# A chunk's row product two chunks behind its marks, with deeper rings for exponents and masked weights

## The chip, the cores and the metric

One core of one Trainium2 chip. The metric is the device time of one execution in microseconds (us). Engines: PE is TensorE, DVE is VectorE, ACT is ScalarE, POOL is GpSimd, SP is SyncE, which issues DMAs here.

## The reference

A small audio tower on 16 images `x` [750, 64], in float32. A strided depthwise convolution with normalisation over the image gives h [375, 64]; then four residual blocks follow: softmax attention with 8 heads, the key-value block below, a Taylor-expanded linear attention, and a mixture of 16 experts with the top 2 of each row. Cut to the block around the change:

```python
q = (x @ Wq).reshape(b, n, HEADS, DIM) * DIM ** (-0.5)
kv_scores, indices = _pk(x, Wq_pk, pk_keys)   # per row and head: the best 16 of 64 x 64 key pairs, softmax over them
k = jnp.einsum('bnhk,bnhkd->bnhd', kv_scores, keys_table[ind])
v = jnp.einsum('bnhk,bnhkd->bnhd', kv_scores, values_table[ind])
sim = jnp.einsum('bihd,bjhd->bhij', q, k)     # causal softmax attention follows, then @ Wo
```

For six of the eight heads the kernel gathers the 16 chosen rows of the table from memory. For the other two (HD = 2) it reads the whole table of 4096 rows and multiplies it with weights that are zero but at the chosen pairs.

## The kernel before, in words

**Four images at a time.** `run` (L298) makes 19 iterations: three to fill, 13 in a loop (`Fori`), three to drain. In the loop's iteration one image is in its back part (key-value attention, Taylor attention, experts), one in its mid part (table rows for the key-value block), one in its keyed part (choice of the best keys, all on DVE, cut into pieces) and one in its front part (convolution, first attention, key scores). The mid part runs for 16 images.

**Slots.** The back and front parts are the frame. Between their steps stand slots, calls of `fill()`, 90 in an iteration of the loop. `plan` (L61) deals the 64 chunks, 18 gathered sums and 3 x 38 key pieces evenly out to the slots; chunks come one at a time, in 64 of the 90 slots. Each engine's program calls `fill()` at its own places, in the same order and with the same plan, so what stands in slot s of one engine stands in slot s of the others. The engines are held together by semaphores alone; each one's instructions run in program order, and a waiting instruction holds up all that stand behind it on its engine.

**A chunk** is 128 rows of the dense table for one of the two heads (CHUNKS = 32 per head, STEPS = 64). Its steps, with the rings between them:

- `chunk_scores` (L534, PE): two bf16 matmuls (L539, L540) put the sum of the pair's scores into an act_bank (three of them, shared in turn with all else that ACT takes from PE).
- `chunk_exp` (L927, ACT; the copy's line is L900): exp into `expS`, a ring of E_RING = 3; it waits until the mask that read the buffer before is through (d_drained).
- `chunk_marks` (L544, PE): one bf16 matmul (L549) puts marks of the chosen pairs into a d_bank (two of them); it waits until the mask of two chunks before is through (d_drained).
- `chunk_mask` (L1173, DVE): `Wt = (mark > 16.5) * expS` (L1180) into a ring of W_RING = 2; it waits for marks, exponent, and the product that read the buffer before (t_done).
- `chunk_rows` (L552, PE): waits for its table load and for its mask (d_drained), then one float32 matmul, recorded as two (L569), adds table rows times `Wt` to `acc_bank`.

After 32 chunks `head_out` on DVE (L1183) scales `acc_bank` into `X` (L1189), and PE's next head waits for that (acc_drained).

**Who does what in the slot of chunk c**: PE (`chunk`, L572): scores(c+2), marks(c+1), rows(c). ACT (L934): exp(c+2). DVE (L1192): mask(c+1). At the start of the mid part `open_heads` does what lies ahead of chunk 0: on PE (L503) transposes of marks and split scores, then scores 0 and 1 and marks 0; on ACT (L916) their copies and exponents 0 and 1; on DVE mask 0 is made in the slot of chunk 0. On ACT, behind `open_heads` comes `ffn_attention` (L1032), whose first step copies the gathered values (L1035).

**Table loads**: SP (`stream`, L360) loads two chunks' rows, 128 KB, into one of four buffers each time that two products are through (t_done).

**Gathers**: POOL issues 288 indirect DMAs per image (L446), eight for each half sum, into a ring of four (`rows`). It waits for PE's gathered sum (`gathered_sum`, L590, matmuls L606) to free an entry.

**The frame's steps that are named below.** `units` (L639): for each of 24 tile-head pairs PE makes scores (L647, L649), DVE their maximum (L1476), ACT the exponent (L987), PE transposes (L657) and multiplies with the values (L666), with a slot in each unit. `taylor_attention` (L758): DVE normalises queries and keys, ACT giving the root, and makes the products phi; PE waits for phi_ready ahead of L772. `conv_stage` (L713): four slots, then PE waits for conv_ready, DVE's filter sums, ahead of L716, then three slots and a second wait ahead of L721. `key_scores` (L725): slot, wait for xn_ready (transposes, L498), slot, matmuls L733; on DVE the slot lies between the statistics (bn_aggr, L1456) and the reciprocal of the root that ACT gives (L908). Experts: L816, L828.

## Time and profile before

| | us |
|---|---|
| median of 3 runs | 7389.59 |
| lowest, highest | 7389.36, 7427.39 |
| profiled execution, its own time | 7434.9 |
| its span, first to last instruction | 7433.2 |
| mean granted TensorE clock | 0.726 of full |

The profile is of one execution. Its span is cut by the images: from 365 us on, an image takes 368 to 441 us, 440 to 441 us in the loop; the mid part's last image ends at 7257 us. A wait is given with the engine and line that waited, and behind the arrow the one that released it. DVEq is DVE's queue (a semaphore raised by DVE itself). A group's mean mixes both levels of TensorE's clock.

### The profile page before, as it was taken

How to read it: one execution, taken by the hardware profiler on the slowest of the kernel's cores; microseconds unless marked ns; L12 is line 12 of the kernel's file. 1: busy time of each engine (PE TensorE's matmuls, PEld its weight loads, DVE VectorE, ACT ScalarE, POOL GpSimd, SP SyncE). 2: the span in 40 equal slices, each digit the busy share in tenths (PEclk: the TensorE clock that was granted, in tenths of full speed). 3: DMA queues.
4: the chain of work that ended last, by engine and by line, in shares of the span. 5: the costliest groups of instructions: out<-in, count | busy, mean ns of one | idle time of the engine just before them, and what ended most of it. 6: DMA issues, size and time to landing. Idle time of an engine off the chain costs nothing.

```text
span 7433.2 us, 117218 instructions
## 1 busy us (share of the span) xinstructions
PE 5259.5 (71%) x29424; PEld 3408.2 (46%) x29424; DVE 3927.7 (53%) x17836; ACT 2203.4 (30%) x5626; POOL 4550.0 (61%) x4643
## 2 busy tenths in 40 slices
PE   5546868687676867767687676767777687775757
PEld 3324545445344544544445454444544455453535
DVE  3664564545555464664545556464664546555222
ACT  2212323232232323223232232323223232231312
POOL 0177666666766666666666765666666566767770
PEclk6576777777777777777777777777777767787775
DMA  0022212122221212122121221212222122222220
GB/s 17 13 60 62 54 52 55 51 55 54 56 57 51 56 51 57 52 55 54 51 54 54 57 54 50 55 50 57 54 54 56 49 53 55 58 57 61 64 64 3
DMA packets 235473, 385.12 MB, mean 52 GB/s; under 512 B 92561, under 2 KB 159698, under 8 KB 234773
## 3 DMA queue, kind: packets, MB, share of 16 engines
q0 software_dynamic: 147456, 302.28, 15.5%
q1 hardware_dynamic: 83022, 72.79, 3.4%
q8 instruction: 314, 5.14, 0.3%
q14 instruction: 385, 3.15, 0.1%
q10 hardware_dynamic: 4296, 1.74, 0.1%
HBM read 374.95 MB, written 1.54 MB: 51 GB/s over the span
## 4 chain that ended last, share of the span: by engine, by line
PE 43%; DVE 24%; POOL 14%; issue 12%; ACT 3%; DMA 1%; DVEq 1%; ACTq 0%; POOLq 0%
POOL rows L446 14%; PE acc_bank L569 5%; PE act_bank L647 4%; PE act_bank L606 3%; PE dve_bank L828 3%; PE dve_bank L666 3%; DVE top_at L1247 3%; PE act_bank L694 2%; PE act_bank L816 2%; DVE Wt L1180 2%; PE act_bank L657 2%; PE act_bank L539 2%; PE dve_bank L788 2%; DVE top L1242 2%; PE act_bank L540 2%
## 5 line engine op out<-in xcount | busy, mean ns | idle before, releaser
L446 POOL DMA_INDIRECT rows<-in_kv_table,index x4608 | 4538.1, 985 | 2701.1 <-issue 1361.2
L569 PE MATMUL acc_bank<-Wt,table 128*128 128x375 f32 x2048 | 1112.5, 634 | 320.6 <-DVE Wt L1180 256.8
L1180 DVE SCALAR_TENSOR_TENSOR Wt<-d_bank,expS 128x375 f32<-128x375 f32 x1024 | 558.1, 546 | 1364.4 <-PE d_bank L549 964.1
L606 PE MATMUL act_bank<-rows,octet_w 128*32 128x128 f32 x9216 | 445.3, 348 | 572.3 <-DMA rows<-in_kv_table,index 478.0
L987 ACT ACTIVATE probs<-act_bank,negmax 125x125 f32<-125x125 f32 (+2 forms) x768 | 360.5, 469 | 1595.5 <-DVE negmax L1476 1533.1
L1476 DVE TENSOR_REDUCE negmax<-act_bank 125x1 f32<-125x125 f32 (+2 forms) x768 | 317.1, 413 | 891.5 <-PE act_bank L649 865.8
L900 ACT ACTIVATE expS<-act_bank 128x375 f32<-128x375 f32 x1024 | 490.7, 483 | 910.9 <-PE act_bank L540 907.4
L647 PE MATMUL act_bank<-QKT 64*125 64x125 f32 (+2 forms) x1536 | 668.9, 524 | 89.9 <-ACT probs L987 64.5
L569 PEld LDWEIGHTS acc_bank<-Wt,table 128*128 128x128 f32 x2048 | 475.8, 251 | 467.0 <-issue 434.6
L606 PEld LDWEIGHTS act_bank<-rows,octet_w 128*32 128x32 f32 x9216 | 323.7, 138 | 702.4 <-issue 697.2
L666 PE MATMUL dve_bank<-Vbuf,probsT 125*125 125x64 f32 x3072 | 544.9, 312 | 2.1 <-issue 0.7
L666 PEld LDWEIGHTS dve_bank<-Vbuf,probsT 125*125 125x125 f32 x3072 | 531.8, 244 | 15.0 <-issue 6.8
L657 PE MATMUL act_bank<-ident,probs 125*125 125x125 f32 x1536 | 429.0, 369 | 151.2 <-ACT probsT L900 147.1
L647 PEld LDWEIGHTS act_bank<-QKT 64*125 64x125 f32 x1536 | 281.7, 229 | 447.6 <-issue 426.5
L539 PE MATMUL act_bank<-splitT,pair_of 128*128 128x375 bf16 x1024 | 407.2, 398 | 4.3 <-issue 2.3
L549 PE MATMUL d_bank<-gT,pickb 128*128 128x375 bf16 x1024 | 409.5, 400 | 0.0
L540 PE MATMUL act_bank<-splitT,part_of 112*128 112x375 bf16 x1024 | 408.5, 399 | 0.0
L657 PEld LDWEIGHTS act_bank<-ident,probs 125*125 125x125 f32 x1536 | 305.1, 246 | 175.7 <-issue 174.8
L900 ACT ACTIVATE KV<-act_bank 125x128 f32<-125x128 f32 x288 | 79.8, 277 | 874.8 <-PE act_bank L606 874.8
L1242 DVE MAX8 top<-scores 125x8 f32<-125x64 f32 x1536 | 228.7, 211 | 165.2 <-DVEq L1286 165.2
L1247 DVE FIND_INDEX8 top_at<-top,scores 125x8 uint32<-125x64 f32 x1536 | 307.5, 219 | 0.0
L900 ACT ACTIVATE probsT<-act_bank 125x125 f32<-125x125 f32 (+2 forms) x768 | 284.2, 370 | 33.5 <-PE act_bank L657 33.5
(280 smaller groups left out, 8008.9 us busy)
## 6 DMA issues: line engine op xcount, KB each, us to landing
rows<-in_kv_table,index POOLq DMA_INDIRECT x4608
table<-in_dense_table SPq DMA_DIRECT2D x516, 128.0 KB
xpad<-in_x SPq DMA_DIRECT2D x16, 187.5 KB, 3.2
out<-outb SPq DMA_DIRECT2D x16, 93.8 KB
W<-in_w ACTq DMA_DIRECT2D x2, 512.0 KB
Wq<-in_wq ACTq DMA_DIRECT2D x1, 128.0 KB
Wk<-in_wk ACTq DMA_DIRECT2D x1, 128.0 KB
Wv<-in_wv ACTq DMA_DIRECT2D x1, 128.0 KB
```

What stands on the lines that cost most here:

```text
L446: pool.indirect_dma_start(rows[:, n % RING, k, :], None, kv_table, bass.IndirectOffsetOnAxis(index[:, tile, at:at + 1], 0)).then_inc(lande ...
L539: pe.matmul(b[:, 0:T], pair_of[:, :], splitT[:, hd, 0, :], start=True, stop=False)
L540: exp_at.append(full("act", pe.matmul(b[:, 0:T], part_of[:, l % 8, :, :].rearrange("p s i -> p (s i)"), splitT[0:PARTS, hd, 1 + l // 8, :] ...
L549: pe.matmul(d_bank[c % D_BANKS][:, 0:T], pickb[:, l * 128:(l + 1) * 128], gT[:, hd, :], start=True, stop=True).then_inc(sems["d_filled"], 1)
L569: pe.matmul(acc_bank[:, 0:T], table[:, at["tab"], c % GROUP, :], Wt[:, c % W_RING, :], start=(l == 0), stop=(l == CHUNKS - 1)).then_inc(se ...
L606: ins = pe.matmul(b[p:p + 32, 0:2 * E], octet_w[:, n % 2, o // 4, 32 * (o % 4):32 * (o % 4 + 1)], rows[:, got % RING, k, :], start=(o % 4 ...
L647: pe.matmul(b[0:TP, 0:n], QT[p:p + E, g, tile * TP:n], KT[p:p + E, g, 0:n], start=True, stop=False)
L657: ins = pe.transpose(b[0:TP, columns(j)], probs[:, (u - 1) % 2, columns(j)], ident[0:TP, 0:TP])
L666: ins = pe.matmul(out_bank[0:TP, h * E:(h + 1) * E], probsT[:, (u - 2) % 2, columns(j)], V[:, j, h * E:(h + 1) * E], start=(j == 0), stop= ...
L900: act.activation(dst, src, func, scale=scale).then_inc(act_drained, 1)
L1180: dve.scalar_tensor_tensor(Wt[:, c % W_RING, :], d_bank[c % D_BANKS][:, 0:T], TOPK + 0.5, expS[:, c % E_RING, :], ALU.is_gt, ALU.mult).the ...
L1247: step(dve.max_index(dst[:, g, lot * 8:lot * 8 + 8], values[:, g, lot * 8:lot * 8 + 8], src(g)))
```

## The change

Both rings get one buffer more, and PE issues scores and marks one chunk further ahead of the product: in the slot of chunk c stand scores(c+3), marks(c+2), rows(c) on PE, exp(c+3) on ACT and mask(c+2) on DVE. What the last chunks' slots no longer hold, `open_heads` and DVE's first chunk hold more: scores 2, marks 1, exponent 2, mask 1. The two d_banks and three act_banks stay.

```diff
--- before.py
+++ after.py
@@ -41,7 +41,7 @@
 GROUP, TABS = 2, 4
 LOADS = STEPS // GROUP
 ACT_BANKS, DVE_BANKS, D_BANKS = 3, 2, 2
-E_RING, W_RING = 3, 2
+E_RING, W_RING = 4, 3
 NEXT_SCORES, NEXT_SCALE = 18, 24
 QUAD = 4
 PIECES, EXP_PIECE, TURN_PIECE = 38, 21, 35
@@ -523,7 +523,9 @@
                 opened_at.append(t.n["act_drained"])
                 chunk_scores(0)
                 chunk_scores(1)
+                chunk_scores(2)
                 chunk_marks(0)
+                chunk_marks(1)
 
             def head_scale(hd):
                 b = bank("act")
@@ -575,10 +577,10 @@
                     need("carried")
                 if l == NEXT_SCALE:
                     head_scale(hd)
+                if c + 3 < STEPS:
+                    chunk_scores(c + 3)
                 if c + 2 < STEPS:
-                    chunk_scores(c + 2)
-                if c + 1 < STEPS:
-                    chunk_marks(c + 1)
+                    chunk_marks(c + 2)
                 chunk_rows(c)
 
             def turn_weights(n):
@@ -923,6 +925,7 @@
                         copy_out(splitT[0:n, hd, part, :], take()[0:n, 0:T])
                 chunk_exp(0)
                 chunk_exp(1)
+                chunk_exp(2)
 
             def chunk_exp(c):
                 b = take()
@@ -935,8 +938,8 @@
                 hd, l = divmod(c, CHUNKS)
                 if l == NEXT_SCALE:
                     copy_out(scale_all[:, :], take()[:, 0:T])
-                if c + 2 < STEPS:
-                    chunk_exp(c + 2)
+                if c + 3 < STEPS:
+                    chunk_exp(c + 3)
                 t.raised("d_drained")
                 if l == 0:
                     t.raised("acc_drained")
@@ -1192,10 +1195,11 @@
             def chunk(c):
                 if c == 0:
                     chunk_mask(0)
+                    chunk_mask(1)
                 elif c % CHUNKS == 0:
                     head_out(c // CHUNKS - 1)
-                if c + 1 < STEPS:
-                    chunk_mask(c + 1)
+                if c + 2 < STEPS:
+                    chunk_mask(c + 2)
                 t.raised("t_done")
                 if c + 1 == STEPS:
                     head_out(HD - 1)
```

## Rows read from the trace of the kernel before

**Rows 1.** The page: busy shares of the engines, and the group of gathers.

```profile
PE 5259.5 (71%) x29424; PEld 3408.2 (46%) x29424; DVE 3927.7 (53%) x17836; ACT 2203.4 (30%) x5626; POOL 4550.0 (61%) x4643
...
L446 POOL DMA_INDIRECT rows<-in_kv_table,index x4608 | 4538.1, 985 | 2701.1 <-issue 1361.2
```

**Rows 2.** Waits, whole run: us in total, times, longest.

```profile
POOL rows L446 <- PE act_bank L606: 1153.8, 148, 142.5
DVE Wt L1180 <- PE d_bank L549: 964.1, 454, 23.7
...
PE acc_bank L569 <- DVE Wt L1180: 256.8, 100, 7.0
...
PE dve_bank L716 <- DVEq L1165: 179.3, 16, 40.7
...
PE dve_bank L772 <- DVEq L1165: 82.6, 15, 8.6
```

**Rows 3.** Windows: length, busy us (instructions) of PE, PEld, DVE, ACT, POOL; clock, DMA.

```profile
2948.70:3389.50 440.80, 323.02 (x1826) 210.50 (x1824) 243.84 (x1112) 136.27 (x349) 283.04 (x288) 0.73 0.20 53
...
6889.00:7257.00 368.00, 235.13 (x1523) 152.83 (x1522) 85.15 (x233) 98.79 (x244) 269.99 (x285) 0.76 0.24 64
```

**Rows 4.** Waits of one image, 2948.7 to 3389.5 us.

```profile
POOL rows L446 <- PE act_bank L606: 72.8, 10, 24.5
...
PE acc_bank L569 <- DVE Wt L1180: 16.2, 6, 6.5
```

**Rows 5.** Timeline of PE, Taylor stage: start, us, instruction, [idle before <- releaser].

```profile
3095.37 0.87 PE L569 MATMUL acc_bank<-Wt,table 128*128 128x375 f32 x2 [0.29 <-DVE Wt L1180]
...
3096.40 0.32 PE L549 MATMUL d_bank<-gT,pickb 128*128 128x375 bf16 x1
3102.59 1.59 PE L569 MATMUL acc_bank<-Wt,table 128*128 128x375 f32 x2 [5.87 <-DVE Wt L1180]
...
3104.33 1.93 PE L606 MATMUL act_bank<-rows,octet_w 128*32 128x128 f32 x32
3111.93 0.26 PE L772 MATMUL dve_bank<-V,Vbuf 125*73 125x9 f32 x1 [5.67 <-DVEq L1165]
```

**Rows 6.** Timeline of PE, behind the experts and in the convolution stage.

```profile
3208.85 0.87 PE L569 MATMUL acc_bank<-Wt,table 128*128 128x375 f32 x2 [1.14 <-DVE Wt L1180]
...
3212.20 1.17 PE L569 MATMUL acc_bank<-Wt,table 128*128 128x375 f32 x2 [2.00 <-DVE Wt L1180]
...
3220.77 1.59 PE L569 MATMUL acc_bank<-Wt,table 128*128 128x375 f32 x2 [6.46 <-DVE Wt L1180]
3231.68 0.34 PE L716 MATMUL dve_bank<-cmom,mean_of_c 64*64 64x2 f32 x2 [9.32 <-DVEq L1165]
```

**Rows 7.** Windows of DVE ahead of L772 and of L716: busy us, clock.

```profile
3096.70:3111.90 15.20, 14.18 (x83) 0.72 0.23 60
3199.00:3231.70 32.70, 29.27 (x71) 0.60 0.20 56
```

**Rows 8.** Waits of DVE, 3199 to 3231.7 us: its one wait for PE.

```profile
DVE Wt L1180 <- PE d_bank L549: 0.6, 1, 0.6
```

**Rows 9.** Timeline, head of the image.

```profile
2960.23 0.86 ACT L900 ACTIVATE expS<-act_bank 128x375 f32<-128x375 f32 x2
...
2960.97 1.17 ACT L1035 ACTIVATE Vbuf<-KV 125x1152 f32<-125x1152 f32 x1
...
2963.72 1.23 PE L748 MATMUL act_bank<-ident,X 64*125 64x64 f32 x6 [1.98 <-ACT QKT L900]
```

**Rows 10.** Timeline, first unit of the back attention.

```profile
2972.28 1.00 DVE L1180 SCALAR_TENSOR_TENSOR Wt<-d_bank,expS 128x375 f32<-128x375 f32 x2
...
2972.97 0.87 PE L569 MATMUL acc_bank<-Wt,table 128*128 128x375 f32 x2 [0.44 <-DVE Wt L1180]
```

**Rows 11.** Timeline, tail of the image before.

```profile
2940.99 0.30 ACT L908 ACTIVATE std<-bagg,eps_ln 125x3 f32<-125x3 f32 x1 [4.48 <-DVEq L1165]
2941.28 0.55 DVE L1180 SCALAR_TENSOR_TENSOR Wt<-d_bank,expS 128x375 f32<-128x375 f32 x1 [0.38 <-DVE bagg L1456]
...
2943.21 0.81 PE L498 MATMUL act_bank<-ident,xn 125*64 125x125 f32 x3 [1.73 <-DVEq L1165]
```

## The prediction

> **What bounds the kernel now.** I read the page's busy shares first. No engine is full: PE 71%, POOL 61%, DVE 53%, ACT 30% [rows 1]. So the bound changes from stage to stage, and a saved wait is worth only what the stage around it gives back. POOL's share understates it: one gather takes 985 ns and costs about 0.30 us of issue on top (1361.2 us over 4608) [rows 1], 1.28 us in all; 288 per image make 369 us. An image of the loop takes 440.8 us, and one with little other work (the last but one window) 368.0 us, which is the gathers' own time [rows 3].
>
> Next the waits of the whole run [rows 2]. The wait that the change aims at is "PE acc_bank L569 <- DVE Wt L1180": 256.8 us in 100 waits, 3.5% of the span. That is the ceiling of the gain. DVE waits 964.1 us for the marks (L549), but a mask is issued by DVE in the slot in which PE issues its marks, before and after, so the change leaves that coupling alone. POOL waits 1153.8 us for PE to free a ring entry.
>
> Then the same list for one image, 2948.7 to 3389.5 [rows 4]: six waits on L569, 16.2 us; POOL 72.8 us, which with 369 us of gathers is the image's 441 us. The image's time is thus the gathers plus the stretches in which POOL stands, and it falls only where the PE work that frees the ring comes earlier.
>
> Last the places of the six waits. Two stand in the Taylor stage (0.29 and 5.87 us), three behind the experts and in the convolution stage (1.14, 2.00 and 6.46 us), one at the first unit of the attention (0.44 us) [rows 5, 6, 10]. What the reader is to see there is the next PE instruction that waits for something else. After the 5.87 us, PE does one product and one gathered sum and then stands 5.67 us at L772, for phi_ready from DVE [rows 5]. After the 6.46 us it does one product and stands 9.32 us at L716, for conv_ready from DVE [rows 6]. DVE itself is busy for 14.18 of the 15.20 us ahead of L772 and for 29.27 of the 32.70 us ahead of L716 [rows 7], and in the longer one it waited 0.6 us for PE [rows 8]. So both stretches are DVE's; PE has time to spare in them.
>
> **The change, part by part.**
>
> *The wait of the row product.* In PE's order, chunk c is scores, marks, rows. Before: marks(c+1) waits for mask(c-1), rows(c) for mask(c), which DVE made one chunk earlier. After: marks(c+2) waits for mask(c) (two d_banks), which stands now two chunks earlier in DVE's order, and rows(c) finds it made. So the wait on L569 goes, and what is left of it stands on L549. What is late next: in the Taylor stage nothing holds PE at 3096.6; the product and the sum end some 3 us later, about 3099, and PE waits about 13 us at L772 in place of 5.67. In the convolution stage the three marks wait for masks that were made at the places of the masks one slot earlier: products at about 3208, 3209 and, after some 2 us of waiting on L549, 3212.5; then 18 us at L716 in place of 9.32. DVE's instructions stay in the same slots, so phi_ready and conv_ready come when they came. Gain taken: 0. Bounds: 0, and the whole 16.2 us per image if DVE did not cover it. Zero is nearer, as PE's following wait on DVE stands right behind each long stall, and DVE could win at most the 0.6 us that it waited.
>
> *The other rings.* exp(c+3) with four buffers waits for mask(c-1), as exp(c+2) with three did; mask(c+2) with three buffers waits for rows(c-1), as mask(c+1) with two did. Both stand in the slots where they stood. Cost 0. No instruction is added: 64 scores, marks, exponents, masks, products and 32 table loads per image as before. The SP queue's loads follow t_done of every second product; in two stages that comes some us earlier, and with DMA engines 20% busy over the image [rows 3] I cost that at nothing.
>
> *The head.* open_heads issues one more pair of scores and one more marks, ACT one more exponent. ACT is the path here: two exponents take 0.86 us, right behind them comes the copy of the values, and PE then stands 1.98 us for ACT's copies (L748) [rows 9]. So +0.43 us. PE's three more matmuls of 0.32 us [rows 5] lie under that wait.
>
> *The first unit.* DVE makes three masks in a row where it made two (1.00 us), and marks(2) now stands behind PE's 0.44 us wait instead of ahead of it [rows 10]. The marks: between 0 and 0.32 us; I take 0.16, since matmuls overlap. The third mask, 0.50 us, would end about 2973.8, when the product that begins at 2972.97 ends too and before which the next unit's scores are not there: taken 0, upper bound 0.50.
>
> *The tail.* Chunks 61 to 63 lose what the head gained. In the second last slot the mask of chunk 63 stands between bn_aggr and the reciprocal: it starts at 2941.28, the root it hides is ready at 2941.29, the mask runs 0.55 us, and PE waits 1.73 us for the result (L498) [rows 11]. After, the mask has been made one slot earlier. So -0.42 us, bounds 0 and -0.55. Two score matmuls fewer before the output projection: 0 to -0.64 us, taken 0, as PE goes on to wait for ACT's copies there.
>
> **Sum:** +0.43 + 0.16 - 0.42 = +0.17 us per image, times 16 = +2.7 us. The bounds without the stalls are +1.25 and -1.19 us per image, +20 and -19 us. The profiled execution took 7434.9 us (span 7433.2 and 1.7 around it), so 7437.6; it stands 45.3 us, 0.6%, above the median of the three runs, 7389.6. Carried to the median: 7392.
>
> **Where rule and row differ.** On PE the same gaps come back in every image: 6 of them in this one, 100 in the run [rows 2, 4]. The row shows them, but it does not show that PE is what limits there. The Trainium skill (Perfetto Trace Analysis, Optimization Strategy) says that the same gap repeating on the engine that should be saturated can mean that there are too few buffers; by that rule four and three buffers are the cure and the sum would be -257 us. I hold PE in those stretches not to be the engine that should be full, as DVE's 29.27 of 32.70 us say [rows 7]. The first rival is this one.
>
> TensorE's clock: it is granted at 0.72 and 0.60 of full on the mean in the two stretches [rows 7]; after the 5.87 us stall a pair of products takes 1.59 us, after the 1.14 us stall 0.87 us [rows 5, 6], so the first ran at 1.2 and the second at 2.4 GHz. The change makes one long idle stretch of two. PE comes out of the 5.67 and the 9.32 us at the lower level already, so I take no loss. The Trainium skill (TensorE: Matmul & The Clock Gate, What's actually happening) has the lower clock as the state of rest and activity as what lifts it, which speaks against merging idle time; by it, too, both restarts are already slow.
>
> **The rivals.**
> 1. *The stalls are really PE's, and come back in full or in part.* For it: 256.8 us and the repeating pattern; the sum that frees POOL's ring at 3104.33 stands behind the 5.87 us stall [rows 5] and would come 5 us earlier. Against: DVE is full, PE waits again right behind. If the Taylor stall alone came back, in 15 images, 15 x 5.87 = 88 us: 7302. If all of it: 7133. Chance 0.17, mostly the first.
> 2. *The head pays and nothing is given back: slower.* The path from the last image's scores to the first gathered sum is one in which POOL stands idle (24.5 us, the longest wait of the image [rows 4]). If exponent (0.43), three matmuls (0.96), marks (0.32) and third mask (0.50) all lay on it, that is 2.21 us, 35 us for 16 images; and if the attention's first products then ran at the lower clock (0.72 us more for one pair), 2.9 us, 47 us: 7437. It decides from 2.3 us per image. Against: ACT covers PE's part, and the tail gives 0.42 back. Chance 0.12.
> 3. *It doesn't do what it says:* as there are still two d_banks, the wait moves whole from L569 to L549. It would be so if PE ran a further chunk ahead in every stage. The time is the forecast's, 7390, but L549 would then hold over 200 us of waiting. Chance 0.13.
> 4. *The forecast:* L569's waits vanish, time unchanged: 0.58.
>
> **How the numbers follow.** About 0.5% (37 us) is what a measurement of this kernel can tell from no change. Within it lie cases 3 and 4, 0.71 together; faster 0.17, slower 0.12. The range takes in the bounds of the small terms (7370 to 7410), reaches down to the Taylor stall's return, 7302, and up to the head's full price, 7437, leaving out the full return of 257 us.
>
> **What would show it.** Right: "PE acc_bank L569 <- DVE Wt" falls from 256.8 to under 20 us; a wait of L549 on DVE Wt of about 2 us per image (some 30 to 50 us) appears; the waits at L772 (82.6) and L716 (179.3 us) [rows 2] grow, to about 190 and 310; POOL's 72.8 us per image stay within 1 us; an image stays 440 to 441 us; the span from the image's start to the first gathered sum grows by about 0.5 us. Wrong: images shorter by over 2 us with POOL's waits shrinking by as much (rival 1), or the first gathered sum over 2 us later with the following stages unchanged (rival 2).

## The result, and the profile after

| | before | after |
|---|---|---|
| median | 7410.05 us (15 runs) | 7438.36 us (15 runs) |
| lowest, highest | 7389.36, 7427.39 | 7417.32, 7451.86 |
| profiled execution's span | 7433.2 | 7435.2 |

The ratio is 1.0042 with an interval of [1.0031, 1.0054]: 28 us slower, where 3 us slower were predicted. Two of the three runs shown ahead of the prediction (median 7389.59) had been low ones; of 15 the median is 7410. The two profiled spans are alike only because the execution profiled before was a long one (7434.9 us), so one profile against one profile says nothing of the difference here. A second profile of the kernel before (run `control` below, 7407.55 us, near the median) serves for that; where the first says something else, it stands beside it.

The lines of the kernel after: L549 is L551, L569 L571, L606 L608, L716 L718, L772 L774, L1180 L1183.

The page of after, the lines that answer to [rows 1], with the row products' group:

```profile
PE 5228.6 (70%) x29424; PEld 3408.4 (46%) x29424; DVE 3927.1 (53%) x17836; ACT 2205.0 (30%) x5626; POOL 4541.5 (61%) x4643
...
L446 POOL DMA_INDIRECT rows<-in_kv_table,index x4608 | 4529.6, 983 | 2715.2 <-issue 1361.7
...
L571 PE MATMUL acc_bank<-Wt,table 128*128 128x375 f32 x2048 | 1075.0, 615 | 67.6 <-DVE X L1192 63.2
```

The waits of the whole run, after (us in total, times, longest):

```profile
POOL rows L446 <- PE act_bank L608: 1170.6, 139, 143.9
DVE Wt L1183 <- PE d_bank L551: 990.5, 470, 23.7
...
PE dve_bank L718 <- DVEq L1168: 297.6, 16, 40.7
...
PE dve_bank L774 <- DVEq L1168: 124.7, 15, 8.9
...
PE act_bank L608 <- ACT expS L902: 59.8, 34, 4.1
...
PE d_bank L551 <- DVE Wt L1183: 56.2, 47, 2.0
...
PE acc_bank L571 <- DVE Wt L1183: 4.2, 14, 0.3
```

Against [rows 2]: the wait that the change aims at is gone, 256.8 to 4.2 us. L718 took up 118 us of it, L774 42, L551 56. And there is a wait that the prediction did not have: the gathered sum on ACT's expS, 59.8 us in 34. Before it was this:

```profile
PE act_bank L606 <- ACT expS L900: 8.5, 25, 0.4
```

POOL's waits did not shrink.

Where the longest stall in the Taylor stage stood [rows 5], PE of after does this (timeline of PE, image from 2975.7 us; start, us, instruction, [idle before <- releaser]):

```profile
3119.14 0.79 PE L571 MATMUL acc_bank<-Wt,table 128*128 128x375 f32 x2
3119.78 0.27 PE L589 MATMUL act_bank<-ident,spread_w 128*128 128x128 f32 x1
3124.15 1.94 PE L608 MATMUL act_bank<-rows,octet_w 128*32 128x128 f32 x32 [4.11 <-ACT expS L902]
3134.89 1.37 PE L774 MATMUL dve_bank<-V,Vbuf 125*73 125x9 f32 x10 [8.81 <-DVEq L1168]
```

and ACT ahead of that sum:

```profile
3121.72 0.24 ACT L1058 ACTIVATE nrm<-nsq 125x48 f32<-125x48 f32 x1 [2.91 <-DVEq L1168]
3121.99 1.28 ACT L902 ACT_TABLE_LOAD   x1
3123.28 0.86 ACT L902 ACTIVATE expS<-act_bank 128x375 f32<-128x375 f32 x2
3124.02 0.28 ACT L902 ACTIVATE octet_w<-act_bank 128x128 f32<-128x128 f32 x1
```

The reader is to see the second cover. The product no longer waits, but the sum behind it needs the copy octet_w, and ACT makes that only after a root that waits for DVE, a table load and two exponents. So of 5.87 us the sum gains at most 1.76. Nor would POOL have gained by it. POOL's waits above 0.6 us, added by place, mean of 13 images of the loop (places in us from the image's start, the first transpose of L507; the first column is the stretch up to the first gathered sum; between 100 and 170 us, where the Taylor stage lies, there are none):

```
               all    0-45  45-100  170-207 207-236 236-262 262-295 295-340
control       71.5    29.7   1.0     13.8    12.1    2.4     7.8     4.7
after         74.4    32.4   0.7     13.0    12.1    2.4     8.0     5.8
change_again  73.7    30.8   1.3     15.7    12.1    1.9     7.6     4.3
```

An image of after takes 444.0 us on that mean (second profile of it, `change_again`: 443.0), one of `control` 441.1. The kernel before's first profile has 443.5, with single images of the loop from 433.6 to 447.5; that they take 440 to 441 us, as was said ahead of the prediction, holds for some of them only. POOL's waits are 73.0 us an image in that profile. The tables by image below are such means.

The first unit of the attention, after, against [rows 10]:

```profile
2994.53 0.45 PE L649 MATMUL act_bank<-QKT 64*125 64x125 f32 x2 [1.15 <-ACT QKT L902]
...
2995.42 1.68 DVE L1183 SCALAR_TENSOR_TENSOR Wt<-d_bank,expS 128x375 f32<-128x375 f32 x3
...
2996.11 0.32 PE L551 MATMUL d_bank<-gT,pickb 128*128 128x375 bf16 x1 [0.60 <-DVE Wt L1183]
2996.74 1.59 PE L571 MATMUL acc_bank<-Wt,table 128*128 128x375 f32 x2 [0.31 <-DVE Wt L1183]
```

and in `control`:

```profile
2968.30 0.45 PE L647 MATMUL act_bank<-QKT 64*125 64x125 f32 x2 [1.15 <-ACT QKT L900]
...
2969.11 0.32 PE L549 MATMUL d_bank<-gT,pickb 128*128 128x375 bf16 x1
2969.87 1.23 PE L569 MATMUL acc_bank<-Wt,table 128*128 128x375 f32 x2 [0.44 <-DVE Wt L1180]
```

From the unit's first scores to the first product it takes 2.21 us in the one and 1.57 in the other: +0.64 us. Before, the marks were made while PE had to wait for the mask anyway. Now they stand behind the wait, and the product starts 0.63 us after them.

### The profile page after: what moved, and what is told of

It is laid out like the page before. It is cut to its first block, busy times and chain, and to the rows that moved or that the text cites. A ratio compares the mean times of both kernels' runs of the same rounds, so it can differ in the third digit from the quotient of the medians.

```text
span 7435.2 us, 117204 instructions
## 1 busy us (share of the span) xinstructions
PE 5228.6 (70%) x29424; PEld 3408.4 (46%) x29424; DVE 3927.1 (53%) x17836; ACT 2205.0 (30%) x5626; POOL 4541.5 (61%) x4643
## 4 chain that ended last, share of the span: by engine, by line
PE 43%; DVE 25%; POOL 13%; issue 12%; ACT 3%; DMA 1%; DVEq 1%; ACTq 0%; POOLq 0%
POOL rows L446 13%; PE acc_bank L571 5%; PE act_bank L649 4%; PE act_bank L608 4%; PE dve_bank L830 3%; PE dve_bank L668 3%; DVE top_at L1251 3%; PE act_bank L696 2%; DVE Wt L1183 2%; PE act_bank L659 2%; PE act_bank L818 2%; PE act_bank L541 2%; DVE top L1246 2%; PE d_bank L551 2%; PE act_bank L542 2%
## 5 line engine op out<-in xcount | busy, mean ns | idle before, releaser
L1183 DVE SCALAR_TENSOR_TENSOR Wt<-d_bank,expS 128x375 f32<-128x375 f32 x1024 | 558.3, 547 | 1355.8 <-PE d_bank L551 990.5
L571 PE MATMUL acc_bank<-Wt,table 128*128 128x375 f32 x2048 | 1075.0, 615 | 67.6 <-DVE X L1192 63.2
L608 PE MATMUL act_bank<-rows,octet_w 128*32 128x128 f32 x9216 | 444.8, 348 | 665.0 <-DMA rows<-in_kv_table,index 516.0
L608 PEld LDWEIGHTS act_bank<-rows,octet_w 128*32 128x32 f32 x9216 | 327.1, 138 | 788.7 <-issue 784.2
L668 PE MATMUL dve_bank<-Vbuf,probsT 125*125 125x64 f32 x3072 | 562.6, 320 | 1.9
L668 PEld LDWEIGHTS dve_bank<-Vbuf,probsT 125*125 125x125 f32 x3072 | 551.1, 252 | 16.4 <-issue 9.2
L571 PEld LDWEIGHTS acc_bank<-Wt,table 128*128 128x128 f32 x2048 | 469.8, 247 | 183.4 <-issue 146.4
L551 PE MATMUL d_bank<-gT,pickb 128*128 128x375 bf16 x1024 | 405.2, 399 | 56.2 <-DVE Wt L1183 56.2
```

What stands on the lines that cost most here:

```text
L551: pe.matmul(d_bank[c % D_BANKS][:, 0:T], pickb[:, l * 128:(l + 1) * 128], gT[:, hd, :], start=True, stop=True).then_inc(sems["d_filled"], 1)
L571: pe.matmul(acc_bank[:, 0:T], table[:, at["tab"], c % GROUP, :], Wt[:, c % W_RING, :], start=(l == 0), stop=(l == CHUNKS - 1)).then_inc(se ...
L608: ins = pe.matmul(b[p:p + 32, 0:2 * E], octet_w[:, n % 2, o // 4, 32 * (o % 4):32 * (o % 4 + 1)], rows[:, got % RING, k, :], start=(o % 4 ...
L668: ins = pe.matmul(out_bank[0:TP, h * E:(h + 1) * E], probsT[:, (u - 2) % 2, columns(j)], V[:, j, h * E:(h + 1) * E], start=(j == 0), stop= ...
L1183: dve.scalar_tensor_tensor(Wt[:, c % W_RING, :], d_bank[c % D_BANKS][:, 0:T], TOPK + 0.5, expS[:, c % E_RING, :], ALU.is_gt, ALU.mult).the ...
```

## The experiments

Where a kernel changes the lead, it does so with two functions in place of the fixed `c + 2` and `c + 1`; S and M are their second arguments. Before: S = c + 3, M = c + 2, rings 3 and 2. After: c + 4, c + 3, rings 4 and 3. PE, ACT and DVE use the same two; what stands ahead of chunk 0 is what they give at c = -1.

```diff
+def scored_by(c):
+    return min(STEPS, S)
+def marked_by(c):
+    return min(STEPS, M)
...
-                if c + 2 < STEPS:
-                    chunk_scores(c + 2)
-                if c + 1 < STEPS:
-                    chunk_marks(c + 1)
+                for k in range(scored_by(c - 1), scored_by(c)):
+                    chunk_scores(k)
+                for k in range(marked_by(c - 1), marked_by(c)):
+                    chunk_marks(k)
```

All were timed beside the kernel before. "us" is the difference of the mean times, "clock" that of the mean granted clocks over the same runs (the kernel before has 0.7287 over 123 runs, the kernel after 0.7235 over its 15).

| run | ratio [95%] | us | clock |
|---|---|---|---|
| control | 1.0005 [0.9989, 1.0021] | +0.6 | -0.0006 |
| head_alone | 1.0018 [1.0005, 1.0030] | +9.0 | +0.0016 |
| tail_alone | 0.9988 [0.9973, 1.0003] | -6.4 | -0.0007 |
| middle_alone | 1.0052 [1.0030, 1.0073] | +38.4 | -0.0084 |
| paced | 1.0038 [1.0026, 1.0049] | +30.1 | -0.0095 |
| scores_ahead | 0.9975 [0.9961, 0.9989] | -21.6 | +0.0026 |
| warm_before | 0.9950 [0.9933, 0.9967] | -37.3 | +0.0098 |
| warm_after | 0.9981 [0.9967, 0.9996] | -13.7 | +0.0074 |
| late_lead | 1.0000 [0.9983, 1.0016] | -3.6 | -0.0025 |
| first_wait | 1.0038 [1.0014, 1.0062] | +28.2 | -0.0073 |
| change_again | 1.0031 [1.0016, 1.0047] | +19.3 | -0.0038 |
| best | 0.9913 [0.9896, 0.9930] | -68.8 | +0.0165 |
| marks_from_one | 1.0031 [1.0017, 1.0046] | +23.0 | -0.0054 |
| not_in_first | 1.0041 [1.0020, 1.0062] | +32.3 | -0.0070 |
| first_work | 1.0003 [0.9990, 1.0016] | +1.2 | -0.0014 |
| best_lead | 0.9964 [0.9952, 0.9976] | -27.3 | +0.0078 |
| best_early | 0.9942 [0.9921, 0.9964] | -48.4 | +0.0052 |
| best_late | 0.9958 [0.9940, 0.9976] | -31.5 | +0.0102 |

**control**: the kernel before again.

> The kernel before, once more. The change measured +28 us (ratio 1.0042), while its profiled execution was no longer than that of before. Two readings. (a) The profiled execution of before (7434.9 us, above all its 15 timed runs) was an unusually long one: then this profile is 15 to 45 us shorter, and the stretches in which it is shorter are those where the change loses. (b) Profiled executions of before are always longer: then this one is again at about 7435. The time is a ratio of 1.000 within 0.0015 in both.

It is reading (a): this profile's span is 7405.8 us.

**The change in three parts.** head_alone:

```diff
-S = c + 3, M = c + 2
+S = max(3, c + 3), M = max(2, c + 2)
```

> Only the head of the change: scores 2, exponent 2 and marks 1 stand in open_heads instead of in the slot of chunk 0; all other slots and the rings as before. Theory HEAD (the head pays and nothing is given back; the profile shows the first unit 0.92 us later per image in the change): +15 us, ratio 1.002, and the first unit begins about 0.9 us later after the image's start than in before. Theory MIDDLE (the loss comes from the chunks between) and theory TAIL: +0 to +7 us, as ACT's extra exponent is taken off the slot of chunk 0 again.

tail_alone:

```diff
-S = c + 3, M = c + 2, rings 3, 2
+S = c + 3 + (c >= 60), M = c + 2 + (c >= 61), rings 4, 3
```

> Only the tail of the change: scores 63 move from the slot of chunk 61 to that of chunk 60, marks and mask 63 from the slot of chunk 62 to that of chunk 61; head and middle as before, rings of four and three. Theory TAIL (the emptier tail lets TensorE's clock fall ahead of the key scores; the profile shows 6.43 us from the first to the last key-score matmul in the change, 5.50 in before): +13 to +15 us, ratio 1.002. Theories HEAD and MIDDLE: -7 to 0 us, as mask 63 is off the path of the layer norm.

middle_alone:

```diff
-S = c + 3, M = c + 2, rings 3, 2
+S = c + 3 if c < 0 or c > 60 else min(c + 4, STEPS - 1)
+M = c + 2 if c < 0 or c > 61 else min(c + 3, STEPS - 1)
+rings 4, 3
```

> Only the middle of the change: open_heads and the last slots are those of before; in the slot of chunk 0 scores, exponents, marks and masks run one chunk further ahead, and stay so up to the slot of chunk 60, with rings of four and three. Theory MIDDLE (PE running ahead of DVE costs something: a longer idle stretch with a lower clock behind it, or the gathered sum behind a busy act_bank): +20 to +28 us, ratio 1.003 to 1.004. Theories HEAD and TAIL: 0 within 7 us. In all, the wait of L569's line on the mask is gone but for the first slots.

The head costs 9 us, the tail's gain cannot be told from nothing, and the middle, which the prediction priced at 0 but for the first unit, costs most: 38 us. middle_alone keeps that first unit's delay (its first product stands 2.17 us behind the first scores on the mean, 1.58 in `control`). The deeper rings alone are not the cause: tail_alone has them too.

**Is it that PE runs ahead?** paced is the kernel after, but every product again waits for the mask behind its own, as it did before in effect:

```diff
-                wait(sems["d_drained"], t.value("d_drained"))
+                ahead = base["d_drained"] + min(c + 2, STEPS)
+                wait(sems["d_drained"], t.value("d_drained", ahead))
```

> The changed kernel, but the product of chunk c waits for the mask of chunk c+1, which DVE makes in the slot of chunk c-1: PE is held at the same places as before the change, with the new order, head, tail and rings. Theory RUN-AHEAD (the middle's +38 us come from PE no longer being held there, so that its work stands in fewer, longer stretches between longer idle ones): the middle's loss goes, head +13 and tail -9 stay: ratio 1.000 to 1.002. Theory ORDER (it comes from the order of the instructions or the bigger rings, not from when PE runs): 1.004 as in the change. The wait on the mask at the product's line should be back at 230 to 270 us.

Its waits, whole run:

```profile
POOL rows L446 <- PE act_bank L609: 1206.1, 155, 143.5
...
PE acc_bank L572 <- DVE Wt L1184: 254.7, 95, 7.0
...
PE dve_bank L719 <- DVEq L1169: 179.1, 16, 40.7
```

The stalls are back (254.7 us, 256.8 before), L719 is back at 179, and the loss is what it was. So the time does not hang on those stalls in either direction, and PE's run-ahead is not the cause.

scores_ahead has the middle's lead for scores alone:

```diff
-S = c + 3, M = c + 2, rings 3, 2
+S = c + 3 if c < 0 or c > 60 else min(c + 4, STEPS - 1), M = c + 2, rings 4, 2
```

> The kernel before with scores and exponents one chunk further ahead (ring of four) from chunk 0 to chunk 60, marks, masks and products as before: PE stays held by the mask. Theory RUN-AHEAD: within 7 us of before, ratio 0.999 to 1.001. Theory ORDER, if it lies with the scores and the banks that PE shares with ACT: +20 to +38 us, ratio 1.003 to 1.005.

It gains 0.25%, which neither theory had. Against middle_alone, which has the marks ahead as well, that is 60 us apart, each taken against its own runs of the kernel before. The harm is in the marks' and masks' lead, not in the scores'.

**The clock.** warm_before and warm_after fill three idle waits of PE (in the front's first attention, and ahead of L716 and L721) with matmuls whose bank is then overwritten. Ahead of L716 they start once DVE has raised taps_done, an earlier signal that PE did not wait for before:

```diff
+            def heat(b, n):
+                for _ in range(n):
+                    pe.matmul(b[:, 0:512], identb[:, :], pickb[:, 0:512], start=True, stop=True)
...
             def attention0():
                 fill()
+                heat(bank("act"), 9)
                 need("xn_ready")
...
             def conv_stage():
                 fills(4)
+                need("taps_done")
+                heat(bank("dve"), 14)
                 need("conv_ready")
...
                 fills(3)
+                heat(bank("dve"), 9)
                 need("conv_ready")
```

> The kernel before with matmuls that nobody reads in three of PE's waits for DVE: 9 of 512 bf16 columns ahead of the wait for xn_ready in the first attention, 14 ahead of the first wait for conv_ready (begun when DVE signals taps_done), 9 ahead of the second. They overwrite a bank that the next real matmul starts afresh. Theory CLOCK (what TensorE's granted clock is behind those waits sets the length of the stretch up to the first attention's units; profiles show 29.7 us where it is high and 32.5 where it is low): the stretch from L716 to the values' projection (L706) is 29 to 30 us in nearly every image, and the kernel 15 to 40 us faster than before, ratio 0.995 to 0.998. Theory NO CLOCK (these waits are DVE's, the clock behind them costs nothing): ratio 1.000, or above it by what the extra matmuls delay.

> The changed kernel with the same extra matmuls. Theory CLOCK: as 12 of 13 images of the change run the stretch from L716 to L706 in 32.5 us and only some of before do, the extra matmuls win more here than in the kernel before, 30 to 50 us, and what stays between the two kernels with extra matmuls is head and tail, under 10 us. Theory NO CLOCK: the change stays about 30 us behind the kernel before with the same extra matmuls.

Both kernels gain about half a per cent (37 us; from the after's 28 to -14 us, 42 us), the stage between L716 and L721 going from 12.9 to 11.2 us an image, that behind it from 18.8 to 17.5. But warm_after stays 24 us behind warm_before. These three waits have a price, yet they are not where the change loses.

**Only late, or only one wait?** Next theory: PE's wait for mask 0 in the first slot, seen above. late_lead has S and M grow from chunk 22 on; first_wait is the kernel before with such a wait, and no lead changed. The wait stands ahead of the marks of chunk 1, not behind them as the expectation has it, so these marks and DVE's mask 1 come later too. best joins the two gains.

```diff
-S = c + 3, M = c + 2, rings 3, 2
+late_lead: S = c + 3 + (c >= 22), M = c + 2 + (c >= 22), rings 4, 3
+best: S = c + 3 + (c >= 0), M = c + 2 + (c >= 61), rings 4, 3, with the heat calls
```

```diff
+                if c == 0:
+                    wait(sems["d_drained"], t.value("d_drained", base["d_drained"] + 1))
                 if c + 1 < STEPS:
                     chunk_marks(c + 1)
```

> The lead of scores and masks grows by one only from chunk 22 on (in the Taylor part), so the first chunks of an image run exactly as before, and the late chunks (22 to 63) exactly as changed. Theory A (the cost is at the image's head and first gathered unit, where two rounds of scores stand instead of one ahead of the first row product, and its mask waits): nothing of it is left, ratio to before 0.998 to 1.001, POOL's wait at the image's boundary as before (about 29.5 us to the first sum). Theory B (the cost is the lead itself while the gathers run: PE ends each chunk's marks at a worse moment): 42 of 64 chunks keep it, ratio 1.003 to 1.005.

> The kernel before, with one wait added: in chunk 0, after the marks of chunk 1, PE waits for mask 0 before it starts the first row product with its own wait, so that the run-up is paid behind the wait. No lead is changed. Theory A (the first unit's extra waits cost by themselves): 0.3 to 0.6 us an image, +5 to +10 us, ratio 1.0007 to 1.0014, and if the boundary amplifies it, +20 us, ratio up to 1.003. Theory B (lead): 1.000.

> The changed kernel once more, on the same chip as the other three. All theories: ratio 1.003 to 1.005 to before. Its profile is a second sample of POOL's boundary wait: theory A wants it 2 to 3 us an image above that of the kernel before, again.

> Scores run one chunk further ahead from chunk 0 on (not at the head), the marks only from chunk 61 on, and idle waits of PE ahead of the first stage and of the two convolution stages are filled with matmuls into banks that are overwritten. Theory A: the gain of the scores ahead (0.25%) and of the filled waits (0.5%) add, ratio 0.991 to 0.994. If they are the same gain (both act through the clock), 0.994 to 0.997.

The change itself came out at 19 us this time, [1.0016, 1.0047]. late_lead is where the kernel before is; one wait an image, 16 in the program, costs 28 us where its own length is 12 (16 x 0.75); best gains 0.87%. Up to here no run spoke against the theory, though the 28 us lie above the +20 that it allowed.

**It falls.** marks_from_one and not_in_first undo just that wait in the kernel after:

```diff
-S = c + 4, M = c + 3
+marks_from_one: S = c + 4, M = c + 2 + (c >= 1)
+not_in_first: S = c + 3 + (c >= 1), M = c + 2 + (c >= 1)
+best_lead: S = c + 3 + (c >= 0), M = c + 2 + (c >= 1), with the heat calls
```

> The changed kernel, but the extra round of marks is not issued in the first slot (chunk 0): it comes in chunk 1, so that PE does not wait for mask 0 ahead of the first row product; the extra scores at the head stay. Theory A (PE's wait for mask 0 in the first slot is the cause, and what it costs beyond itself it costs through the granted clock of the next 13 us): most of the loss is gone, what is left is the head (about +0.8 us an image) less the tail (about -0.5 us), ratio 0.998 to 1.0015; granted clock in the 13 us after the first unit's scores 0.72 or more (0.64 to 0.68 in the changed kernel). Theory B (the lead of the masks at large): 1.003 to 1.005.

> Both leads grow in chunk 1 instead of at the head: everything of the change but the head and the first slot. Theory A: the tail's gain is left, ratio 0.997 to 1.000. Theory B: 1.003 to 1.005.

> The best kernel so far (scores ahead from chunk 0 on, filled waits), with the marks ahead from chunk 1 on instead of from chunk 61 on. Theory A: the same as that one, 0.990 to 0.993. Theory B: worse by 0.003 to 0.005, 0.994 to 0.996.

All three lose as if nothing had been undone. In the timeline of not_in_first the first product stands 1.57 us behind the first scores again. The wait is enough to lose 28 us in the kernel before, but it isn't what the kernel after loses by.

first_work puts work near where first_wait puts waiting, behind the marks of chunk 1 and not ahead of them:

```diff
+                if c == 0:
+                    for _ in range(5):
+                        pe.matmul(acc_bank[:, 0:512], identb[:, :], pickb[:, 0:512], start=True, stop=True)
                 t.raised("d_drained")
                 wait(sems["d_drained"], t.value("d_drained"))
```

> The kernel before with five matmuls of 512 columns (into the bank that the first row product then overwrites) between the marks of chunk 1 and the wait for mask 0: the first product starts later by about as much as with the added wait (0.6 to 0.8 us), but PE works in that time instead of standing. Theory C (the idle time of PE in the first slot lowers the granted clock behind it, and that is the amplification): +5 to +12 us or less, ratio 0.998 to 1.0016, clock 0.72 or more in the 13 us behind. Theory D (the delay itself is amplified, as a later chain meets POOL's start): as the added wait, 1.003 to 1.005, clock 0.65.

PE's timelines in the same image, first_wait:

```profile
2993.12 0.45 PE L649 MATMUL act_bank<-QKT 64*125 64x125 f32 x2 [1.15 <-ACT QKT L902]
...
2994.85 0.47 PE L549 MATMUL d_bank<-gT,pickb 128*128 128x375 bf16 x1 [0.75 <-DVE Wt L1182]
2995.48 1.59 PE L569 MATMUL acc_bank<-Wt,table 128*128 128x375 f32 x2 [0.16 <-issue]
2997.00 0.78 PE L649 MATMUL act_bank<-QKT 64*125 64x125 f32 x2
```

and first_work:

```profile
2979.63 0.45 PE L650 MATMUL act_bank<-QKT 64*125 64x125 f32 x2 [1.15 <-ACT QKT L903]
...
2980.61 1.24 PE L569 MATMUL acc_bank<-pickb,identb 128*128 128x512 bf16 x5
2981.68 0.79 PE L572 MATMUL acc_bank<-Wt,table 128*128 128x375 f32 x2
2982.41 0.48 PE L650 MATMUL act_bank<-QKT 64*125 64x125 f32 x2
```

The product comes 2.36 us after the scores in the one and 2.05 in the other (1.57 in `control`). Behind the wait a product takes 1.59 us and the next scores 0.78; behind the work 0.79 and 0.48. Windows of the 13 us from the first scores on, three images; first_wait (length, busy us of PE, PEld, DVE, ACT, POOL; then the granted clock):

```profile
1654.50:1667.50 13.00, 11.91 (x34) 6.58 (x34) 8.09 (x54) 4.14 (x15) 0.00 (x0) 0.59 0.03 11
2993.10:3006.10 13.00, 10.71 (x36) 5.67 (x36) 8.10 (x54) 4.22 (x16) 0.00 (x0) 0.74 0.04 11
4310.10:4323.10 13.00, 11.88 (x34) 6.59 (x34) 8.08 (x54) 4.17 (x15) 0.00 (x0) 0.59 0.03 11
```

`control`:

```profile
1647.60:1660.60 13.00, 12.16 (x36) 6.82 (x36) 8.02 (x55) 4.43 (x16) 0.00 (x0) 0.61 0.04 11
2968.30:2981.30 13.00, 10.75 (x36) 5.89 (x36) 8.24 (x56) 4.52 (x17) 0.00 (x0) 0.74 0.04 11
4282.30:4295.30 13.00, 10.84 (x36) 5.87 (x36) 8.21 (x55) 4.61 (x17) 0.00 (x0) 0.74 0.04 11
```

and first_work:

```profile
1655.60:1668.60 13.00, 10.77 (x61) 6.30 (x65) 9.08 (x63) 4.50 (x17) 0.00 (x0) 0.82 0.03 11
2979.60:2992.60 13.00, 10.82 (x65) 6.41 (x69) 9.08 (x63) 4.48 (x17) 0.00 (x0) 0.84 0.04 11
4306.80:4319.80 13.00, 10.39 (x65) 6.31 (x69) 9.08 (x63) 4.46 (x17) 0.00 (x0) 0.86 0.03 11
```

The mean of 13 images is 0.645 with the wait, 0.72 in `control`, 0.84 with the work. With the wait the kernel loses 28 us, with the work nothing. But the two runs differ in more than waiting against working. Counted from the unit's first scores, mean of 13 images:

| | DVE's mask 1 starts | second unit's scores start |
|---|---|---|
| control | 1.35 us | 2.63 us |
| first_wait | 2.18 us | 3.71 us |
| first_work | 1.35 us | 2.77 us |

The wait puts the next unit off by 1.08 us, 17 us over 16 images, and the work by 0.14 us, 2 us. The interval of first_wait goes from 10 to 46 us. So its 28 us may hold a part that the slower clock adds, but these two runs don't show one. And a high clock behind the first scores is worth no time by itself: it is 0.84 in first_work and 0.72 in `control`, and the two take the same.

**In which stage?** best_early and best_late split the loss of 41 us between best and best_lead:

```diff
-best: M = c + 2 + (c >= 61)
+best_early: M = c + 2 + (1 <= c < 22 or c >= 61)
+best_late: M = c + 2 + (c >= 22)
```

> The best kernel, with marks and masks one chunk further ahead in chunks 1 to 21 alone (the first attention stage and what directly follows it). Mean granted clock of the best kernel's runs less its before's: +0.0165; with the lead in chunks 1 to 63: +0.0078. Theory E (the marks' lead does its harm in the attention stage, where the products stand between the units): all of it here, ratio 0.9955 to 0.997, clock difference about +0.008. Theory F (it does it evenly over the chunks): a third of it, 0.992 to 0.994. Theory G (it does it in the later stages, by where PE's idle time goes): 0.991 to 0.992.

> The best kernel, with marks and masks one chunk further ahead from chunk 22 on. Theory E: as the best kernel, 0.990 to 0.992, clock difference about +0.016. Theory F: two thirds of the loss, 0.994 to 0.9955. Theory G: all of it, 0.9955 to 0.997, clock difference about +0.008.

Against best they are 20 and 37 us behind. The interval of best_early overlaps that of best a little and that of best_late more; that of best_late is clear of best's. That the harm is done in the first attention stage alone is excluded by best_late, and the rest isn't told apart.

**Where it shows.** The sums of 13 windows, one per image, from the attention's first scores to its output projection (L677; chunks 0 to 18), with the first three windows; scores_ahead:

```profile
762.00:863.50 101.50, 84.72 (x519) 53.53 (x519) 68.56 (x315) 32.13 (x107) 66.20 (x67) 0.78 0.21 55
1204.90:1304.00 99.10, 81.37 (x519) 51.35 (x519) 68.63 (x315) 31.94 (x107) 66.03 (x67) 0.82 0.22 56
1638.80:1740.40 101.60, 84.39 (x517) 53.41 (x518) 68.52 (x315) 31.98 (x107) 66.27 (x67) 0.78 0.21 55
...
sum 1314.60, PE 1078.47 PEld 684.62 DVE 890.82 ACT 415.82 POOL 867.49; mean PE 82.96 PEld 52.66 DVE 68.52 ACT 31.99 POOL 66.73
```

middle_alone:

```profile
767.20:869.10 101.90, 85.41 (x520) 53.77 (x520) 69.01 (x316) 31.96 (x107) 66.25 (x67) 0.78 0.21 55
1200.90:1304.70 103.80, 90.46 (x519) 56.81 (x520) 69.04 (x316) 32.21 (x107) 65.42 (x67) 0.72 0.20 54
1648.00:1751.80 103.80, 90.44 (x518) 56.75 (x519) 69.03 (x316) 32.19 (x107) 65.41 (x67) 0.72 0.20 54
...
sum 1330.70, PE 1124.86 PEld 710.79 DVE 896.74 ACT 417.45 POOL 858.77; mean PE 86.53 PEld 54.68 DVE 68.98 ACT 32.11 POOL 66.06
```

The same matmuls (519 or 520, as the marks stand one chunk ahead) keep PE busy 3.6 us longer, at 0.72 to 0.78 of the clock in place of 0.78 to 0.82 in these images, and the stage is 1.24 us longer. About 0.6 us of that is the first unit, as said above. best_lead has no delay there (1.58 us to its first product), and its stage is still longer than that of best: 101.7 us against 99.8, with no kind of wait in it that best does not have. Over the nine profiles with the marks ahead in this stage its mean length is 102.7 us, over the ten without (first_wait left out) 101.6. For the change itself it is less: 103.2 us in both profiles of after, 102.6 and 103.1 in the two of the kernel before. In the second attention stage the means with and without lie less than 1 us apart, and the two profiles of after differ by 2.0 us there.

What of this reaches the image's time is seen in POOL, as an image is its 369 us of gathers and POOL's waits. POOL's wait up to the first gathered sum is 28.2 us in scores_ahead and 30.2 in middle_alone (all its waits: 69.9 and 74.2), and 27.9 in best and 29.3 in best_lead (68.0 and 69.5). Between 45 and 170 us it waits 0.5 to 1.8 us in these four, so a slower PE is covered by the gathers there. That puts 2.0 of 4.3 us and 1.4 of 1.5 us of what the marks' lead costs POOL ahead of the first sum, some 31 us from the image's start; of the rest, 1.4 us stand between 170 and 207 us in middle_alone. In late_lead and best_late, where the marks' lead begins later, the first wait stays short (27.7 and 27.6 us), and it is the wait between 170 and 207 us that is long: 17.0 and 17.1 us, against 13.8 in `control` and 14.4 in best.

Over all 18 runs the time goes with the clock: the differences in us and in clock of the table lie near a line of -3870 us per 1.0, with a correlation of -0.94. Not each of them: head_alone is 9 us slower at a clock that is 0.0016 higher. Within the runs of one and the same kernel (313 runs, each against the mean of its kernel's runs taken with it) the slope is -3450 with -0.62. So 0.001 of mean clock goes with 3.5 us. Which of the two brings the other about, these figures don't say.

## Why the prediction was wrong, point by point

- *L569's waits go, what is left stands on L549; L716 and L772 take it up.* Right: 4.2 us left (under 20 predicted), L718 297.6 (310). L551 has 56.2, a little above its 30 to 50. L774 rose to 124.7 only, not 190, since the gathered sum ahead of it waits for ACT, 59.8 us: the prediction had nothing hold PE there.
- *Stalls give back 0.* Right, and for more reasons than it gave. It named DVE, behind PE. ACT stood behind it too, and POOL waits for nothing in the Taylor stage. paced, with the stalls put back, shows it.
- *The first rival, and the Trainium skill's rule on repeating gaps (Perfetto Trace Analysis, Optimization Strategy).* The gap repeated 100 times, more buffers removed it, and the time rose by 28 us; with the gap put back in paced the time stayed. In those stretches PE wasn't the engine that should be full. That rival is excluded. So is the third, that the wait moves whole: 56 of 257 us moved to L551.
- *The head, +0.43 us.* Right by the rows: L748's first matmul comes 11.13 us after the image's start, 10.69 in `control`. Timed alone the head is +9 us, 0.6 us an image.
- *The first unit, +0.16 us.* Mis-sized: 0.64 us. The step counted the marks' own 0.16 to 0.32 us behind the wait, and not that the product that follows starts 0.63 us behind the marks.
- *The tail, -0.42 us.* The rows gave 0.54 us (the mask's end at 2941.83, the root at 2941.29), and no row leads from there to 0.42. The sum's lower bound, -1.19 us an image, also takes the head at 0, for which there was no row; with the head's 0.43 it is -0.76. What the tail gained was given back at once: the key scores (L733) start 0.63 and 0.45 us earlier after L688 (7.65 and 7.83 in the two profiles, 8.28 in `control`), but from there to the image's end it takes 9.35 and 9.11 us in place of 8.53. tail_alone's -6.4 us can't be told from 0.
- *The new order in all slots between head and tail: "Cost 0", and on the clock "So I take no loss".* This is the step that failed, and the one that the miss hangs on. The prediction counted instructions and slots, found them the same, and took nothing for issuing them in another order. best_lead and best differ in nothing but the place of marks and masks 3 to 62, and stand 41 us apart; middle_alone and scores_ahead stand 60 us apart, with the first unit's delay in it; not_in_first, which has neither the head nor that delay, loses 32 us although it has the scores' lead too. On the clock, the prediction looked at PE coming out of two stalls, at the lower level either way. That was right as far as it went: behind the longer one, from L716 to L721, it takes 12.9 us before and 12.9 and 12.6 after. It took the clock of all other stages to stay. Over their runs the kernel before has 0.7287, the kernel after 0.7235: by 3450 us per 1.0 this is 18 of the 28 us, if what holds within one kernel holds between the two. The other 10 are then left for head, first unit and tail, which measured by rows are about +0.44, +0.64 and 0 us an image, 17 us. The two counts overlap, since a slower clock lengthens these steps too, so they can't be added up to the microsecond. The Trainium skill (TensorE: Matmul & The Clock Gate, What's actually happening) has activity as what lifts the clock from its state of rest. warm_before agrees with that (+0.0098, -37 us), and so do the 13 us behind the first scores in first_work and first_wait (0.84 and 0.645).
- *POOL's waits within 1 us, an image 440 to 441 us, the first gathered sum 0.5 us later.* The last is wrong: the sum starts 32.9 and 32.8 us from the image's start in the two profiles of after, and 31.3 and 30.8 in the two of the kernel before, so 1.5 to 2.1 us later. Against `control` the others are wrong too (POOL's waits +2.9 and +2.2 us an image, the image +2.9 and +1.9). Against the first profile they are +1.4 and +0.7, and +0.5 and -0.5, so two profiles of each kernel hardly settle them. As a sign the second was no use: the kernel before's own images were not within 440 to 441.
- *"About 0.5% (37 us) is what a measurement can tell from no change."* Too wide: over 15 and 15 runs the interval is 0.12% to either side, 9 us.
- *The second rival, head pays and nothing is given back, 7437.* It had the right number and sign, with POOL's first wait longer as it said (29.7 to 32.4 us and 30.8). That was luck: its mechanism is at most a third, as head_alone is 9 us, and kernels without head and first slot (not_in_first) lose 32. Parts don't add: head, and not_in_first, which is the rest, make 41 us against 28 and 19 measured for the whole.

What stays open: why marks and masks one chunk further ahead cost time and lower the granted clock, when the matmuls are the same. It needs no wait in the first slot, no head, no run-ahead of PE; it shows with the idle waits filled and unfilled alike, and it isn't confined to the first attention stage. late_lead, at 1.0000, has the scores' lead too, which alone gained 22 us; with that lead in both kernels, the marks' lead from chunk 22 on costs 37 us (best_late against best). That the clock is the cause of the 28 us, and does not merely go along with them, is argued from how the two go together, and not shown: no run changes the clock of the kernel after and nothing else.

## What to carry to other kernels

When the trace shows an engine waiting, ask for the second and third cover: here DVE stood behind PE's stall, ACT behind the sum that followed in the Taylor stage, and POOL, whose ring was to be freed, wasn't waiting in that stage at all. An instruction issued a slot earlier isn't free because it is the same instruction: give the order itself a term, or test it by itself, as scores_ahead and middle_alone do. In a kernel where TensorE is busy 70% and runs between its two clock levels, a schedule change of under 1 us an image can't be priced by its own length: leave some 0.5% on the slower side (the change cost 0.42%, its middle 0.52%), and test such a change with idle time filled by matmuls as well. Take a profile of each kernel twice, and compare mean clocks over all runs before reading causes out of a difference of one profile; and if waits of PE have no cure, filling them can be worth more than removing them (warm_before: 0.9950; with the scores' lead as well, best: 0.9913).

## What the runs showed of the hardware

- One wait of 0.75 us per image, ahead of marks and a product (first_wait), goes with 28 us [10, 46] of 7410, of which 17 are the next unit's delay of 1.08 us. Five matmuls of 512 columns (1.24 us) between marks and product (first_work) cost nothing that can be measured: 1.0003 [0.9990, 1.0016]. In the timelines shown, the product's two matmuls behind the wait ran at 1.2 GHz (1.59 us), behind the work at 2.4 GHz (0.79 us).
- 32 matmuls per image that compute nothing (warm_before) make the kernel 37 us faster, with the mean clock 0.0098 higher.
- The kernel before, run 135 times on several chips beside the others, takes 7379 to 7447 us. Within one kernel's runs 0.001 of mean clock goes with 3.5 us (313 runs, correlation -0.62).
